# A joined attention stage of a graph network: score pieces in the gathered row, another order of the matmuls, and a loop of eight groups

### What does this kernel compute?

```python
h = (node_features @ W + b).reshape(N, 4, 32)
s_i = einsum('nhf,hf->nh', h, attn[0, :, :32])
s_j = einsum('nhf,hf->nh', h, attn[0, :, 32:])
eij = leaky_relu(s_i[tgt] + s_j[src], 0.2)
m = segment_max(eij, tgt)
ex = exp(eij - m[tgt])
alpha = ex / segment_sum(ex, tgt)[tgt]
out = segment_sum(alpha[:, :, None] * h[src], tgt) + h
```

### Which lines change?

- The gathered row grows from 132 to 140 words. The words go by head: 32 features, the score, and two spare words. The square stage cuts the scores into bf16 pieces once per node and puts them into the spare words, where the attention stage cut them once per gathered edge. The attention stage transposes them straight out of the gathered row; the small copy of the position planes goes from VectorE to ScalarE.
- TensorE's order in a body: before, scores, pairs 1 to 3, plain, rows, main (with the clearing of the sums), turned, pair 0; after, scores, pair 1, clearing, pair 2, rows, pair 3, plain, main, turned, pair 0. Registers with the places are loaded further ahead.
- The running maximum is kept in two tables, for even and odd tiles, so neighbours don't wait for one another; `tops` joins them with one more operation.
- The weight sum lies behind its head in `ACC`, so `rescale` is one operation. The clamp at zero before the exponential goes from VectorE to ScalarE, as a Relu with reversed sign.
- ScalarE copies the turned rows in two pieces.
- The hardware loop has eight groups in an iteration, where it had four.

```diff
-        G = sb("G", [P, RING, K, RW])
+        GF = sb("GF", [P, RING * K * TW])
+        GW = GF[:, 0:RING * K * RW]
+        G = GW.rearrange("p (r k w) -> p r k w", r=RING, k=K)
+        GT = GF[:].rearrange("p (r k w) -> p r k w", r=RING, k=K)
...
+                    def split_scores(n):
+
+                        at = TO[n % 2].rearrange("p b (h c) -> p b h c", c=SEG)[:, :, :, HD]
+                        high, mid, low = (TO[n % 2][:, :, i * SEG + SUM:(i + 1) * SEG].bitcast(BF16) for i in range(3))
+                        q.wait_ge(s_ev, (n + 1) * PER * evs)
+                        q.tensor_copy(high, at).then_inc(s_pc, 1)
+                        q.wait_ge(s_pc, 4 * n + 1)
+                        q.tensor_tensor(REST, at, high, ALU.subtract).then_inc(s_pc, 1)
+                        q.wait_ge(s_pc, 4 * n + 2)
+                        q.tensor_copy(mid, REST).then_inc(s_pc, 1)
+                        q.wait_ge(s_pc, 4 * n + 3)
+                        q.tensor_tensor(low, REST, mid, ALU.subtract).then_inc(s_pc, 1)
...
-                rings(q, ring)
+                for i in range(-early, 0):
+                    body(0, i)
+                ring(0)
+                pairs = (RINGS - 2) // 2
+                with q.Fori(0, pairs) as u:
+                    ring(2 * u + 1)
+                    ring(2 * u + 2)
+                for j in range(2 * pairs + 1, RINGS):
+                    ring(j)
...
-                        gather(q, r, HROW, RW, s_got)
+                        for k in range(K):
+                            q.indirect_dma_start(GT[:, r, k, :], None, HTAB,
+                                                 bass.IndirectOffsetOnAxis(ap=IDS[:, r, k:k + 1], axis=0)).then_inc(s_got[r], 16)
...
+                    def planes(j, r, d):
+                        x, rx, jx = behind(j, r, d)
+                        if not there(x):
+                            return
+                        wait(q, s_ts, x - 1)
+                        q.copy(PLANES[rx % 2], MPW[:, bass.ds(x * MROW, MROW)]).then_inc(s_pl2, 1)
...
-                        q.wait_ge(s_z, 4 * x + 4)
-                        q.activation(G[:, rx, :, D:RW], Z[rx % 2], ACT.Exp).then_inc(s_ex, 1)
+                        q.wait_ge(s_z, 3 * x + 3)
+                        q.activation(BELOWZ, Z[rx % 2], ACT.Relu, scale=-1.0).then_inc(s_nz, 1)
+                        q.wait_ge(s_nz, x + 1)
+                        q.activation(GH[:, rx, :, :, HD], BELOWZ, ACT.Exp, scale=-1.0).then_inc(s_ex, 1)
...
-                        q.copy(ROWS[rx % 2][0:3 * K, :], ROWST).then_inc(s_sj, 1)
+                        q.copy(ROWS[rx % 2][0:4 * K, 0:HEADS * P], ROWST[:, 0:HEADS * P]).then_inc(s_sj, 1)
+                        q.copy(ROWS[rx % 2][0:3 * K, HEADS * P:], ROWST[0:3 * K, HEADS * P:]).then_inc(s_sj, 1)
...
-                        regs = blocks(q, BREGB, x)
+                        at = fetched(q, K, (NB - 1) * 2 * HEADS, first=K)
                         q.wait_ge(s_ot, x + 1)
-                        q.wait_ge(s_md, 4 * x + 4)
...
-                        q.wait_ge(s_pc, 5 * (x + 1))
-                        wait(q, s_sj, x)
-                        wait(q, s_z, 4 * (x - 2) + 3)
+                        q.wait_ge(s_got[rx], 16 * K * (jx + 1))
+                        q.wait_ge(s_pl2, x + 1)
+                        wait(q, s_sj, 2 * x)
+                        wait(q, s_z, 3 * (x - 2) + 3)
                         for hd in range(HEADS):
-                            q.transpose(ROWST[:, hd * P:(hd + 1) * P], PIECES[rx % 2][:, hd].rearrange("p q k -> p (q k)"), IDENTB[:])
-                        m = q.transpose(ROWST[:, HEADS * P:(HEADS + 1) * P], PLANES[rx % 2], IDENTB[:])
+                            q.transpose(ROWST[:, hd * P:(hd + 1) * P], GB16[:, rx, :, 2 * SUM + hd], IDENTB[:])
+                        m = q.transpose(ROWST[0:3 * K, HEADS * P:(HEADS + 1) * P], PLANES[rx % 2], IDENTB[:])
                         m.then_inc(s_ts, 1)
+
+                    def clear_sums(j, r, d):
+                        x, rx, jx = behind(j, r, d)
+                        if not there(x):
+                            return
+                        wait(q, s_add, x)
+                        for i in range(3):
+                            q.matmul(SUMS[:, i * 512:i * 512 + 3 * RW], ZERO[:, 0:P], ZERO[:, 0:3 * RW], start=True, stop=False, skip_group_check=True)
 
                     def main(j, r, d):
                         x, rx, jx = behind(j, r, d)
                         if not there(x):
                             return
-                        places = words_of(q, REGS[96:97, :], x * 2 * K, K, 1536 - RW, first=K)
-                        wait(q, s_add, x)
-                        for i in range(3):
-                            q.matmul(SUMS[:, i * 512:i * 512 + 3 * RW], ZERO[:, 0:P], ZERO[:, 0:3 * RW], start=True, stop=False, skip_group_check=True)
+                        at = fetched(q, K, 1536 - RW)
                         q.wait_ge(s_of, x + 1)
                         q.wait_ge(s_wd, x + 1)
                         q.wait_ge(s_wa, x + 1)
                         for k in range(K):
-                            m = q.matmul(SUMS[:, bass.ds(places[k], RW)], OH[:, rx % 2, k, :], G[:, rx, k, :], start=False, stop=False,
+                            m = q.matmul(SUMS[:, bass.ds(at[k], RW)].rearrange("p (h c) -> p h c", c=SUM), OH[:, rx % 2, k, :], GH[:, rx, k, :, 0:SUM], start=False, stop=False,
                                          skip_group_check=True)
                         m.then_inc(s_mm, 1)
 
                     def body(j, r):
                         scores(j, r, 0)
-                        for n in range(1, PAIRS):
-                            pair(j, r, 1, n)
+                        pair(j, r, 1, 1)
+                        clear_sums(j, r, 0)
+                        pair(j, r, 1, 2)
+                        words_at(j, r, 0, 0)
+                        rows(j, r, 2)
+                        pair(j, r, 1, 3)
                         plain(j, r, 1)
-                        rows(j, r, 2)
                         main(j, r, 0)
+                        words_at(j, r, 1, 1)
                         turned(j, r, 1)
                         pair(j, r, 2, 0)
...
-                    def pieces(j, r, d):
+                    def words_at(j, r, d):
+
                         x, rx, jx = behind(j, r, d)
                         if not there(x):
-                            return
-                        high, mid, low = (PIECES[rx % 2][:, :, i, :] for i in range(3))
-                        at = G[:, rx, :, D:RW].rearrange("p k h -> p h k")
-                        q.wait_ge(s_got[rx], 16 * K * (jx + 1))
-                        wait(q, s_ts, x - 1)
-                        q.tensor_copy(PLANES[rx % 2], MPW[:, bass.ds(x * MROW, MROW)]).then_inc(s_pc, 1)
-                        q.tensor_copy(high, at).then_inc(s_pc, 1)
-                        q.wait_ge(s_pc, 5 * x + 2)
-                        q.tensor_tensor(REST, at, high, ALU.subtract).then_inc(s_pc, 1)
-                        q.wait_ge(s_pc, 5 * x + 3)
-                        q.tensor_copy(mid, REST).then_inc(s_pc, 1)
-                        q.wait_ge(s_pc, 5 * x + 4)
-                        q.tensor_tensor(low, REST, mid, ALU.subtract).then_inc(s_pc, 1)
+                            return None
+                        n = K if d else 1
+                        at = 0 if d else K + 1
+                        return words_of(q, BREGB, x * K, n, NB - 1, first=at), words_of(q, GB, x, 1, NB - WIN, first=at + n)[0]
...
-                            wait(q, s_mx, x * K + k)
-                            a = MJW[:, bass.ds(regs[k] * HEADS, HEADS)]
+                            wait(q, s_mx, x * K + k - 1)
+                            a = MJS[k % 2][:, bass.ds(at[0][k] * HEADS, HEADS)]
...
-                        q.wait_ge(s_z, 4 * x + 3)
-                        q.tensor_scalar(z, z, 0.0, None, ALU.min).then_inc(s_z, 1)
...
+                        q.tensor_tensor(TOPS, even, odd, ALU.max).then_inc(s_md, 1)
+                        q.wait_ge(s_md, 5 * x + 2)
+                        q.tensor_tensor(tops3, tops3, seen[:, :, 0:HEADS], ALU.add).then_inc(s_md, 1)
...
-                        q.tensor_tensor(rows, rows, bcast(FADE.unsqueeze(2), P, HEADS, HD), ALU.mult).then_inc(s_rs, 1)
-                        q.tensor_tensor(a[:, D:RW], a[:, D:RW], FADE, ALU.mult).then_inc(s_rs, 1)
...
+                        a = acc_of(at[0][0], RW).rearrange("p (h c) -> p h c", c=SUM)
+                        q.tensor_tensor(a, a, bcast(FADE.unsqueeze(2), P, HEADS, SUM), ALU.mult).then_inc(s_rs, 1)
...
-                        x, rx, jx = behind(j, r, 1)
-                        regs = blocks(q, BREGB, x) if there(x) else [None] * K
                         reduce(j, r, 1, 0)
-                        rescale(j, r, 0)
+                        ahead, at = words_at(j, r, 1), words_at(j, r, 0)
```

(14 more changed lines are left out.)

### Where does the old version spend its time?

How to read it: one execution, slowest core, us unless ns; L and a number is a source line. 1 busy time by engine, 2 the same in 40 slices (tenths; PEclk the granted TensorE clock), 3 DMA queues, 4 the chain that set the end, 5 groups by cost and what they waited for, 6 DMA issues and landing times. The chain is left out here.

```text
span 13320.1 us, 189431 instructions
## 1 busy us (share of the span) xinstructions
PE 7349.2 (55%) x41367; PEld 5824.4 (44%) x41588; DVE 7216.4 (54%) x16580; ACT 2582.6 (19%) x7590; POOL 8163.6 (61%) x8897
## 2 busy tenths in 40 slices
PE   7555555733333344444448857777777772333333
PEld 4444444433333343444436734555554542333333
DVE  5788888443333342222228977776767775333334
ACT  5000000200000022222220044444444442000000
POOL 0777777277777757777771135555555553777776
PEclk9677777865655666665669989888888896556655
DMA  5211111421222221111117711111111112222222
GB/s 192 59 52 52 52 52 52 162 62 52 53 52 52 52 56 53 53 53 53 53 53 186 193 44 38 38 37 37 38 37 38 37 38 65 54 54 54 54 54 65
DMA packets 641219, 843.44 MB, mean 63 GB/s; under 512 B 167554, under 2 KB 476683, under 8 KB 640868
## 3 DMA queue, kind: packets, MB, share of 16 engines
q0 software_dynamic: 270832, 566.96, 16.6%
q1 hardware_dynamic: 238120, 211.16, 5.1%
q10 hardware_dynamic: 131916, 62.14, 1.8%
HBM read 598.24 MB, written 243.90 MB: 63 GB/s over the span
## 5 line engine op out<-in xcount | busy, mean ns | idle before, releaser
L1094 POOL DMA_INDIRECT G<-HROW,IDS x3424 | 3247.4, 948 | 2409.9 <-issue 1217.9
L1094 POOL DMA_INDIRECT G<-TAB,IDS x3328 | 3185.4, 957 | 1327.1 <-issue 999.2
L1194 PE MATMUL PSUM<-G,OH 128*128 x7040 | 1608.2, 420 | 2716.1 <-SPq L1126 2641.4
L1194 PEld LDWEIGHTS PSUM<-G,OH 128*128 128x128 f32 x7040 | 1496.0, 323 | 2828.2 <-issue 2828.2
L1433 POOL DMA_INDIRECT MSG<-G,IDS x1664 | 1621.2, 974 | 610.4 <-issue 507.1
L1421 PE MATMUL PSUM<-ACC,SCR 128*128 x3520 | 803.0, 417 | 980.5 <-ACT PSUM L1346 978.9
L1111 ACT COPY IDS<-IDXA 128x8 int32 (+1 forms) x624 | 122.8, 198 | 6099.8 <-PE PSUM L1194 4044.7
L1177 DVE TENSOR_TENSOR ACC<-ACC,PSUM 128x129 f32 x1760 | 512.2, 291 | 1314.2 <-PE PSUM L1194 1093.6
L1177 DVE TENSOR_TENSOR X<-X,PSUM 128x128 f32 x1760 | 504.9, 287 | 1307.4 <-PE PSUM L1194 1079.4
L1421 PEld LDWEIGHTS PSUM<-ACC,SCR 128*128 128x128 f32 x3520 | 745.9, 317 | 1020.2 <-issue 1020.2
L1328 PE MATMUL PSUM<-G,OH 128*128 x3520 | 838.3, 414 | 593.8 <-DVE ACC L1090 384.2
(11 more groups left out here) (354 smaller groups left out, 11137.6 us busy)
## 6 DMA issues: line engine op xcount, KB each, us to landing
G<-MSG ACTq DMA_DIRECT2D x880, 66.0 KB, 2.2
G<-MSG SPq DMA_DIRECT2D x880, 66.0 KB, 2.1
G<-HROW,IDS POOLq DMA_INDIRECT x3424, 2.5
G<-TAB,IDS POOLq DMA_INDIRECT x3328, 2.5
TAB<-SCR SPq DMA_DIRECT2D x100, 512.0 KB, 2.6
TAB<-OH SPq DMA_DIRECT2D x96, 512.0 KB, 2.6
MSG<-G,IDS POOLq DMA_INDIRECT x1664, 2.3
G<-HROW SPq DMA_DIRECT2D x14, 896.0 KB, 7.5
```

The costliest lines, as they stand in the source:

```text
L1094: q.indirect_dma_start(G[:, r, k, 0:row], None, table, bass.IndirectOffsetOnAxis(ap=IDS[:, r, k:k + 1], axis=0)).then_inc(s_got[r], 16)
L1194: m = q.matmul(sums(r, k), OH[:, r % 2, k, :], rows[k], start=True, stop=True)
```

### How fast was the old version?

| what | value |
|---|---|
| time, median of 3 executions | 13307.69 us (13298.81 to 13312.88) |
| the profiled execution, its own time | 13321.94 us |
| its span in the profile | 13320.1 us |
| stretch 8300 to 10900 us (2600 us of attention): TensorE matmul busy | 1938.31 us |
| VectorE busy there | 1832.40 us |
| ScalarE busy there | 1202.40 us |
| GpSimd busy there | 1337.78 us |
| granted TensorE clock there | 0.88 |

### Faster or slower?

Change in run time: -4.5%.

The changed kernel takes 12706.35 us (median of 4, 12685.82 to 12725.67) against 13309.33 us (median of 4, 13298.81 to 13312.88); the ratio is 0.9548, with a 95% interval of 0.9531 to 0.9565. That is 603 us less, and 214 us less than predicted.

What follows compares the result with a forecast made beforehand. The prediction took a loop of waits among TensorE, VectorE and ScalarE in the attention stage, not one engine, to bound the kernel. Its terms were 13308 - 330 - 80 + 20 = 12918 us, with a range of 12,780 to 13,100 us.

Steps and rivals of the forecast that it cites:

- The main matmuls can then follow the copy: Attention stage: main matmuls start when ScalarE's copy of the plain matmuls ends, 1.4 us earlier; with the clamp 330 us.
- The clamp gives about 0.2 us more: Attention stage: taking the clamp from VectorE's chain gives about 0.2 us a group, of which little may stay.
- The loop's end: Attention stage's hardware loop: VectorE stands up to 3.1 us once an iteration; half the iterations save about 80 us.
- The 20 us for the square and the final stage: Outside the attention stage: four small operations per chunk, waits for stores and wider rows to read cost about 20 us.
- The rival, a falling clock: Attention stage: TensorE's clock falls from 0.88 towards 0.59, 2.7 us more a group, 13,500 us; chance of slower 0.03.

Runs made afterwards that it cites:

- control: The changed kernel, with the semaphore counts in the gather passes outside the attention stage read by a load that asserts their bounds; 12754.88 us.

### Why was the prediction wrong?

The kernel took 12706 us where 12,920 us was predicted, with a range of 12,780 to 13,100: the direction was right and the size too small, 603 us measured for 388 forecast.

**The main cause of the outcome.** In the kernel before, each of the 220 groups of the attention stage passed a chain that began with the third of its four maximum steps and ended with the main matmuls: VectorE cut the scores into pieces, TensorE transposed them, loaded its registers, cleared the sums, and only then ran the main matmuls, 3.23 us (median) after ScalarE's weighing had been ready for them. After the change that is 0.26 us. The steady interval, the value that a tenth of the intervals from group to group do not exceed, fell from 13.14 to 11.04 us: 2.10 us a group, 460 of the 631 us that the stage became shorter. With this chain put back (old order on TensorE, piece operations on VectorE that the transposes wait for, late register loads, one table of maxima) and the loop of four with it, the changed kernel took 13158.5 us against 12754.9 us of its control, and its steady interval went from 11.04 to 13.05 us. So 2.01 of the 2.10 us a group, 440 us, are shown to be this chain's. No single part carries it: with TensorE's order alone undone the kernel took 105 us more, with the piece operations alone added, unread, 42 us more. Undone together, with the transposes waiting for the pieces, they cost 170 us, with the register loads too 286 us. The last 0.69 us of the interval came back with the table of maxima and the registers taken ahead of the clearing, and those two were not separated.

**"The main matmuls can then follow the copy": this step failed.** The prediction let the main matmuls start when ScalarE's copy of the plain matmuls ends, and counted 1.4 us from there, plus 0.1. That copy serves the next group. The main matmuls wait for the copy of a body earlier and for the weighing, and after the change they started 0.25 us after the weighing, before the copy of the same body had ended. In a group of the kernel before, the weighing ended at 9508.42 and the main matmuls began at 9511.24, 2.82 us later; of that 2.57 us were won. The way from the turned copy to the weighing gave 0.36 us back and the main matmuls 0.10, and about 2.1 us stayed. The term was 330 us and measured 460 us.

**"The clamp gives about 0.2 us more": it gave nothing.** From ScalarE's turned copy to its weighing the kernel before took 4.39 us and the changed one 4.75 us in the median. The clamp moved to ScalarE, where it stands in the same chain: from VectorE's first operation on the scores to the weighing it is 1.24 us, where it was 1.15. The rest lies ahead of it, 0.20 us before the fetching matmuls start, whose cause stays open, and 0.07 us before VectorE follows them, with its register loads and the rescale now in that place.

**The loop's end: right in kind, and about right in size.** The term was 80 us for 27 ends. With the loop of four alone put back the kernel took 83 us more than its control. The prediction had called the idle time there one without visible reason. The trace does show one: it goes with transfers of instructions. From 8300 to 10300 us there are 168 packets of instructions before, 148 after, 206 with the loop of four alone; a loop iteration there has about 5 packets with four groups and about 7 with eight, and in all three kernels three of them fall in the interval across the loop's end. In the run with the whole chain and a loop of four there were none, and that interval was 13.89 us, 0.84 us over the steady one, where in the kernel before it was 16.88, 3.7 us over. The Trainium skill, in the page "Runtime: NRT & Kernel Launch", section "Instruction fetch mechanics", says that a taken branch whose target is not among the two pages held must first fetch it; the packets at the loop's end agree with that. Why that one loop of four needed none, while two others did, was not found.

**What the prediction had no term for: groups at half clock that are gone.** Beside the 460 us of the steady interval and about 90 us of the loop's ends (194 us over the steady interval before, 104 after) stand the other intervals. In the kernel before, 79 of them ended with main matmuls of more than 2.3 us, which ran wholly or in part at the lower of TensorE's two clocks: 1.96 us is what they take at 2.4 GHz and 3.73 us at 1.2 GHz. These intervals averaged 14.79 us, 130 us over the steady one in all. After the change there is none of that kind. In the whole stage the lower clock was granted for 734 of 3208 us before and for 458 of 2577 us after. With the chain and the loop of four put back, 65 such intervals returned, 84 us in all; with the loop of four alone none did, so they go with the chain. The remaining intervals took back 50 us (6 us over the steady one before, 56 after), and their cause stays open. The four together, 460 + 90 + 130 - 50, are the 630 us of the stage.

**The 20 us for the square and the final stage: none came.** The first turned copy comes at 7843 us before and at 7840 us after, and 2267 us follow the stage, where 2270 us did.

**The rival, a falling clock, did not come with this change, but it exists.** The granted clock of the stage rose from 0.88 to 0.91. With the new order kept and the transposes waiting for VectorE's pieces, TensorE stood about 3.0 us in each group (median), the clock of the stretch from 8300 to 10300 us fell from 0.91 to 0.81, the same matmul took 0.61 us where it had taken 0.38, and the kernel took 13498 us, more than before the change. The clock is a part of that, by estimate 1.2 us a group: from the transposes to the main matmuls it took 3.18 us, where 2.0 had been counted from matmuls at the higher clock. The Trainium skill, page "TensorE: Matmul & The Clock Gate", section "HAM oscillation — how this bites in real kernels", describes a kernel that falls back to the low clock at each wait between its groups of matmuls; this run agrees in kind, with the lower clock in the matmuls after the wait.

### What carries over to other kernels?

In a software pipeline, find for the matmul that ends a turn every semaphore it waits for, with the group that each one belongs to, and measure the time from the last true operand to its start. That gap, here 3.2 us a group, is the most that a new order can win; here 2.1 us of it stayed. A new order and the place of a producer belong together: with the new order kept and the pieces back on VectorE, the kernel was 1.5% slower than before the change. Small operations and register loads cost much on such a chain, and little beside it: five VectorE operations of together 1 us a group cost 42 us unread, and 701 us more once the transposes of the new order waited for them. A chain with long waits for TensorE also costs clock, and a sum of waits alone leaves that out.

### What did the runs show of the hardware?

- The end of a hardware loop of this size cost 2.8 to 4.8 us an iteration over the steady interval in most kernels here (16.88 against 13.14 us before, 15.49 against 11.04 us in the control) and 0.84 us in one, and the cheap one was the only one without instruction transfers in that stretch. With three instruction packets of 8 KB in that interval it was 3.7 to 4.8 us, with two 2.8 to 3.4 us.
- Loading eight registers on TensorE just before the clearing matmuls was visible as idle time ahead of them, in the median 0.72 us in the kernel before and 0.28 and 0.48 us in two runs that put it back. Together with the load just before the scores it cost 116 us in 220 groups; loaded one step ahead, there was no idle time ahead of the clearing matmuls.
- A changed form of the register load in the gather passes, with the bounds of the value asserted, cost 49 us in the whole kernel.
- The same 16 main matmuls took 1.96 us at the higher clock and 3.73 us at the lower one.
